# Two-layer transformer on one core: waits dropped and reordered, register loads of the expert blocks gathered

## The chip, the cores and the metric

The kernel runs on one NeuronCore of a Trainium2 chip. Five engines work side by side, each with its own instruction stream: TensorE (PE; its weight loads are shown as PEld), VectorE (DVE), ScalarE (ACT), GpSimd (POOL) and SyncE (SP, which here issues DMAs). They order themselves by semaphores: an instruction may wait until a semaphore has reached a count. The metric is the device time of one execution in microseconds; lower is better.

## What is computed

Two layers in sequence, each an attention and a feed-forward part, each followed by a residual sum and a layer norm over 256 features. There are 1024 tokens (2 sequences of 512).

```python
x = L0_attn_x                                          # (2, 512, 256)
x = _layernorm(x + _L0_attn_ref(x, ...), axis=-1)      # retention, 8 heads of 32, decay mask, group norm, SiLU gate
x = _layernorm(x + _L0_ffn_ref(x, w1, w2, w3), axis=-1)  # ternary weights: hidden = sigmoid(x1) * x2
x = _layernorm(x + _L1_attn_ref(x, ...), axis=-1)      # causal softmax, 16 heads of 16
x = _layernorm(x + _L1_ffn_ref(x, ...), axis=-1)       # shared expert (704) + the best 2 of 8 experts (176 each)

# _L1_ffn_ref
probs = jax.nn.softmax(logits, axis=-1)
rw, sel = jax.lax.top_k(probs, TOP_K)
sh = _silu_and_mul(x @ Ws_gate_up, I_SH) @ Ws_down
shared_out = sh * jax.nn.sigmoid(x @ W_sgate.T)
gu = jnp.einsum('th,ehi->eti', x, We_gate_up)
h = _silu_and_mul(gu, I_MOE)
eo = jnp.einsum('eti,eih->eth', h, We_down)
sparse_out = jnp.einsum('eth,te->th', eo, combine)
```

## The kernel before

Tokens stand in 8 tiles of 128 rows (`NT`), four to a sequence or batch (`TB`, `NB`). Every float32 operand of a big product is kept as a head and a rest in float16, and a product is the sum of three: head by head, head by rest, rest by head. ScalarE writes the head of a result from PSUM, VectorE (or GpSimd) the rest.

The work is cut into steps such as `("bu", j)`. One list, `ORDER`, fixes their order by hand, and each engine goes through the same list (`SCHEDULE`) and issues its own part of each step. `PLACE[step]` holds the PSUM tile of a step (three double tiles `psum_a`, two single ones `psum_b`), the step that used the tile before, and the count that `pe_done` reaches when PE has done the step. `NTH[step]` is how many steps of the kind have come up to here.

PE's part of a step has two kinds of waits: for the data (`pe.wait_ge(hb_rest, j + 1)`), and in `claim(step)` (L587 to L604) for the reader of the PSUM tile's former content. VectorE's part often has `finished(step)`, a wait for PE, and then a wait for ScalarE's head, which ScalarE writes after it has itself waited for PE. `link(...)` on VectorE waits at once for the instruction that it wraps.

Where several waits are written ahead of one instruction, the one written first is carried by the instruction itself, and each further one becomes an instruction of its own (EVENT_SEMAPHORE) ahead of it, on the engine's sequencer.

The last stretch is the sparse expert part. The router (`rt`, `rc`, `rk`) finds two experts for each token, GpSimd scatters the tokens' rows into the DRAM buffer `expert_in`, grouped by expert (`sx`). For each batch VectorE then works out a table (`rb`, L1392 to L1410): the batch's tokens make up to 15 blocks (`BB`) of 128 rows; `blk_r[j]` is the row where block j begins, `blk_u[j]` the place of its expert's weights in `ws`. There are 30 blocks (`NBLK`). Then, for each block:

- SP loads its 128 rows from `expert_in` into one of ten slots `XB` (L542 to L554). It waits at a batch's first block for the scatters (`sent`) and the table (`tabled`), reads the row number into a register for each block (`value_load`, L553) and issues the DMA with it (L554).
- `bi` (VectorE, L1427 to L1440): once for each group of five blocks (`GROUP`), after all five have landed: the targets and weights of their rows.
- `bx` (PE L882): transposes the block; `bu` (PE L885 to L894): reads the weight place (`value_load`, L889), then the product with the gate and up weights at that place; ScalarE tanh (L1103), VectorE L1457 and L1458; `bt` (PE L901): transpose; `bd` (PE L908): the product with the down weights; ScalarE (L1115) scales it, GpSimd (L1537) scatters the rows to `expert_out`.

Between them stand the shared expert (`su`, PE L863, VectorE L1417 and L1418; `sd`, PE L616) and the last tiles of the second attention (`ya`, PE L832, VectorE L1342 and L1343, which write `y`; `ty`, `wo`). At the end `os` and `fin` gather the experts' rows and norm them.

Of the two waits of this step the first is for the data, the second for the buffer:

```python
                    offset[j] = pe.value_load(blk_u[0:1, j:j + 1], min_val=0, max_val=(NE - 1) * REC)
                    pe.wait_ge(xb_rest, j + 1)
                    claim(step)
```

Of the kernel before, what the change touches and what calls it, by code (L numbers as in the profile page):

```python
# [298 lines left out]
def build_two_layers(nc: bass.Bass, xT, x, wqkvg, wo, wqkv1, wsh, wexp, w12, w3, bias_rows, gate_cols,  # L299
# [7 lines left out]
    with ExitStack() as ctx:  # L307
# [110 lines left out]
        blk_u, blk_r, blk_to = (cut([NBLK], u32) for _ in range(3))  # L418
# [10 lines left out]
        OB = sb("block_out", [P, 4, D])  # L429

# [14 lines left out]
        def psum16(step):  # L445
# [36 lines left out]
        routed, counted, placed, rows_clear, tabled = (  # L482
            sem(n) for n in ("routed", "picks_counted", "placed", "rows_cleared", "block_table"))
# [29 lines left out]
        def _(sp):  # L513
# [28 lines left out]
            for g, (a, e) in enumerate(GROUPS):  # L542
                b = a // BB
                if a % BB == 0:
                    for t in range(b * TB, b * TB + TB):
                        sp.wait_ge(sent[t], 32)
                    sp.wait_ge(tabled, 2 * b + 1)
                if g >= 2:
                    sp.wait_ge(targets, g - 1)
                for j in range(a, e):  # L550
                    if j >= 2 * GROUP:
                        sp.wait_ge(pe_done, PLACE[("bx", j - 2 * GROUP)][3])
                    row = sp.value_load(blk_r[0:1, j:j + 1], min_val=0, max_val=(NB * SLOTS - 1) * P)  # L553
                    sp.dma_start(XB[:, j % (2 * GROUP), :], expert_in[bass.ds(row, P), :]).then_inc(block_in_slot[j % (2 * GROUP)], 16)  # L554
# [16 lines left out]
        def _(pe):  # L571
            mm = nc.tensor.matmul


# [6 lines left out]
            def claim(step):  # L581
# [4 lines left out]
                if last[0] == "rb":  # L586
                    pe.wait_ge(tabled, 2 * NTH[last])  # L587
                elif last[0] == "tq":
                    pe.wait_ge(q_up, NTH[last])
                    pe.wait_ge(k_up, NTH[last])  # L590
                elif last[0] == "qk":
                    pe.wait_ge(st_rest, NTH[last])
                    pe.wait_ge(qkv_copied, NTH[last])
                elif last[0] == "pv":
                    pe.wait_ge(yu, NTH[("pv", last[1], last[2], TB - 1)] // TB)
                elif last[0] in ("wo", "dn"):
                    layer = LAYER.get(last[0], last[1])
                    pe.wait_ge(z_ready[layer], NTH[("ln", layer, last[-1])])
                elif last[0] == "tx":
                    pe.wait_ge(x_rest[last[1]], NTH[last])  # L600
                elif last[0] == "ya":
                    pe.wait_ge(y_ready, NTH[("ty", last[1] * TB + last[2])])
                else:
                    pe.wait_ge(reader[last[0]], NTH[last])  # L604
# [24 lines left out]
            offset = {}  # L629
            for step in SCHEDULE:  # L630
# [4 lines left out]
                if kind == "proj":  # L635
                    t = step[1]
                    if t == 0:
                        pe.wait_ge(rest_cut, NTH[("split", 0)])
                    if t == TB:
                        pe.wait_ge(rest_cut, NTH[("split", 3)])  # L640
# [3 lines left out]
                    def weights(k):  # L644
                        if k < KD:
                            pe.wait_ge(rest_cut, NTH[("split", 1 + k)])
                        else:
                            pe.wait_ge(bias_cut, 1)
                            pe.wait_ge(con16_in, 16)
                    ins = cut_product([(ps[:, 0, :], 0), (ps[:, 1, 0:D], 512)], x_tiles(t),  # L650
                                      lambda k, b, c: w[:, b, k, c:c + (D if c else 512)], 0, None if t else weights)
                elif kind == "pg":
                    b = step[1]
                    pe.wait_ge(rest_cut, NTH[("split", 3 if b else 2)])
# [8 lines left out]
                elif kind == "tqk":  # L663
                    t = step[1]
                    pe.wait_ge(rotated, t + 1)
# [3 lines left out]
                elif kind == "sc":  # L669
                    _, t, hf = step  # L670
                    pe.wait_ge(qkT, t + 1)
# [6 lines left out]
                elif kind == "kv":  # L678
                    t = step[1]
                    pe.wait_ge(rotated, t + 1)  # L680
# [4 lines left out]
                elif kind == "ret":  # L685
                    t = step[1]
                    c = t % TB
                    pe.wait_ge(pT, NTH[("sc", t, 1)])
                    if c:
                        pe.wait_ge(state, NTH[("kv", t - 1)])  # L690
                    claim(step)
                    if t == 0:
                        pe.wait_ge(con_in, 16)
# [10 lines left out]
                elif kind == "vr":  # L704
                    t = step[1]
                    pe.wait_ge(ret_copied, t + 1)
# [4 lines left out]
                elif kind == "rx":  # L711
                    t = step[1]
                    pe.wait_ge(rstd_wide, t + 1)
# [3 lines left out]
                elif kind == "ty":  # L717
                    pe.wait_ge(y_ready, NTH[step])
# [3 lines left out]
                elif kind == "wo":  # L722
                    _, layer, t = step
                    pe.wait_ge(y_rest if layer else y0_rest, NTH[step])
                    if layer == 0 and t == 0:
                        pe.wait_ge(rest_cut, NTH[("split", 4)])
# [5 lines left out]
                elif kind == "tx":  # L732
                    _, layer, t = step
                    pe.wait_ge(ln_done[layer], NTH[("ln", layer, t)])
# [3 lines left out]
                elif kind == "gsum":  # L738
                    pe.wait_ge(sums, 3)
                    claim(step)  # L740
                    ins = mm(ps[:, 0:4], ones, gs[:, :], start=True, stop=True)
                elif kind == "up":
                    _, n, m = step
                    rows = P if m < FM - 1 else LAST
                    if m == 0:
                        pe.wait_ge(x_rest[0], NTH[("tx", 0, TB * n + TB - 1)])
                        pe.wait_ge(quant, 3)
# [908 lines left out]
```

## Time and profile before

| | |
|---|---|
| median of 3 runs (lowest, highest) | 446.43 us (441.73, 446.45) |
| the profiled execution, its own time | 447.27 us |
| its span, first to last instruction | 445.5 us |
| mean granted clock of TensorE | 0.932 of full speed |
| busy share of the span: PE, PEld | 80%, 45% |
| DVE, ACT, POOL | 69%, 50%, 40% |
| chain that ended last: PE, DVE, ACT | 39%, 20%, 7% |
| the same: issue, SP's queue | 6%, 4% |

A busy share is an average over the whole span. The chain that ended last is followed back from the last instruction: at each step to what released it, or else to the instruction before it on its engine. "Issue" is time in which the engine waited for nothing that the profile shows; SPq, PEldq or DVEq mark instructions that an engine's sequencer runs. L numbers are lines of the kernel before.

### The profile page before, as it was taken

The page shows a single profiled execution, that of the slowest core. Times are in us where ns is not written, and L with a number is a line of the kernel's source. Part 1 is how long each engine was busy: PE and PEld are TensorE (multiplying, and loading weights), DVE is VectorE, ACT ScalarE, POOL GpSimd, SP SyncE. Part 2 cuts the span into 40 slices and gives each one's busy share as a digit, 9 for nine tenths or more (in the row PEclk, how much of TensorE's full clock was granted, in tenths as well). Part 3 has the DMA queues.
Part 4 walks back from the last instruction along what each step waited for, and adds up shares of the span by engine and source line. Part 5 has one row for each costly group of instructions (what it writes and reads, how often), then busy time and mean ns, then how long its engine had stood idle before and what let it go on. Part 6 is the DMA issues. An engine that isn't in the chain of part 4 may idle for free.

```text
span 445.5 us, 8262 instructions
## 1 busy us (share of the span) xinstructions
PE 357.6 (80%) x2700; PEld 201.9 (45%) x2700; DVE 308.0 (69%) x807; ACT 222.0 (50%) x464; POOL 177.5 (40%) x216
## 2 busy tenths in 40 slices
PE   0877778779797788888787788876999989999890
PEld 0345556544565333343462432333665544455460
DVE  4664587745788973663799857665688786586635
ACT  4594744446255347888731366751424344545410
POOL 3265585455430025433200136741206453435634
PEclk9996998689999999999896688998799999999997
DMA  7999999111001000252100001123001115251241
GB/s 229 332 256 210 215 214 245 45 40 49 0 2 49 0 1 2 55 167 87 47 1 1 0 3 36 61 72 86 24 14 61 61 62 131 86 166 69 75 136 67
DMA packets 25981, 38.53 MB, mean 86 GB/s; under 512 B 2258, under 2 KB 21266, under 8 KB 25938
## 3 DMA queue, kind: packets, MB, share of 16 engines
q1 hardware_dynamic: 23732, 31.93, 28.0%
q0 software_dynamic: 2208, 6.07, 3.8%
q8 instruction: 24, 0.39, 0.4%
q14 instruction: 17, 0.14, 0.1%
HBM read 30.88 MB, written 17.49 MB: 109 GB/s over the span
## 4 chain that ended last, share of the span: by engine, by line
PE 39%; DVE 20%; ACT 7%; issue 6%; SPq 4%; POOL 2%; DMA 2%; POOLq 0%; DVEq 0%; ACTq 0%
DVE arena_mixers L1334 7%; PE psum_a L616 6%; PE psum_a L894 5%; PE psum_a L753 5%; PE psum_a L908 4%; PE psum_a L863 2%; PE psum_b L825 2%; PE psum_b L616 2%; ACT arena_mixers L1064 2%; SPq L553 2%; SPq L554 2%; PE psum_b L765 2%; PE psum_a L815 2%; PE psum_b L882 1%; DMA arena_ffn<-expert_in 1%
## 5 line engine op out<-in xcount | busy, mean ns | idle before, releaser
L1548 POOL TENSOR_TENSOR ln_rstd<-ln_var_eps,minus_half 128x1 f32<-128x1 f32 x32 | 22.0, 686 | 84.2 <-DVE ln_var_eps L1161 84.1
L616 PE MATMUL psum_a<-cut_weights,x_transposed 128*128 128x512 f16 (+1 forms) x210 | 38.4, 332 | 13.9 <-DVE cut_weights L1170 12.6
L1334 DVE TENSOR_REDUCE arena_mixers<-psum_a 128x2 f16<-128x768 f32 (+3 forms) x44 | 47.1, 1126 | 0.9 <-PE psum_a L799 0.7
L1064 ACT ACTIVATE arena_mixers<-psum_a 128x1024 f32<-128x1024 f32 (+2 forms) x48 | 40.6, 885 | 9.7 <-PE psum_a L815 9.5
L1537 POOL DMA_INDIRECT expert_out<-block_out,arena_ffn x30 | 29.4, 981 | 31.0 <-ACT block_out L1115 27.2
L1565 POOL TENSOR_SCALAR_AFFINE_SELECT arena_mixers<-arena_mixers 128x256 f32<-128x256 f32 (+1 forms) x48 | 24.3, 513 | 36.8 <-ACT arena_mixers L1064 36.5
L894 PE MATMUL psum_a<-cut_weights,stage 128*128 x180 | 33.9, 326 | 5.2 <-issue 4.4
L863 PE MATMUL psum_a<-x_transposed,cut_weights 128*128 128x512 f16 (+1 forms) x144 | 34.2, 388 | 0.7 <-ACT arena_mixers L1064 0.4
L616 PEld LDWEIGHTS psum_a<-cut_weights,x_transposed 128*128 128x128 f16 x210 | 19.9, 103 | 29.4 <-DVE cut_weights L1170 13.3
L1553 POOL TENSOR_TENSOR arena_ffn<-arena_ffn 128x512 f16<-128x512 f32 (+1 forms) x12 | 14.0, 1176 | 43.3 <-ACT arena_ffn L1034 43.3
L825 PE MATMUL psum_b<-arena_mixers 128*32 128x512 f32 (+3 forms) x256 | 25.9, 484 | 6.3 <-POOL arena_mixers L1565 4.6
L1170 DVE SCALAR_TENSOR_TENSOR cut_weights<-stage,cut_weights 128x1024 f16<-128x1024 f32 (+3 forms) x21 | 23.9, 1155 | 9.0 <-ACT cut_weights L932 8.9
L908 PE MATMUL psum_a<-cut_weights,stage 128*128 (+1 forms) x180 | 27.8, 273 | 1.8 <-DVE stage L1458 0.8
L894 PEld LDWEIGHTS psum_a<-cut_weights,stage 128*128 128x128 f16 x180 | 16.6, 100 | 18.2 <-issue 11.8
L796 PE MATMUL psum_a<-constants 128*128 128x128 f16 x128 | 15.6, 232 | 10.1 <-DVE arena_mixers L1334 8.7
L753 PE MATMUL psum_a<-x_transposed,arena_ffn 128*128 128x512 f16 (+1 forms) x96 | 23.7, 401 | 0.0
L1115 ACT ACTIVATE block_out<-psum_a,arena_ffn 128x256 f32<-128x256 f32 x30 | 14.2, 473 | 16.1 <-PE psum_a L908 16.1
L863 PEld LDWEIGHTS psum_a<-x_transposed,cut_weights 128*128 128x128 f16 (+1 forms) x144 | 13.9, 102 | 17.2 <-issue 1.9
L932 ACT ACTIVATE cut_weights<-stage 128x1024 f16<-128x1024 f32 (+4 forms) x21 | 18.1, 896 | 6.8 <-DVE stage L1140 3.5
L1103 ACT ACTIVATE stage<-psum_a 128x176 f32<-128x176 f32 x30 | 9.5, 316 | 23.7 <-PE psum_a L894 23.7
L815 PE MATMUL psum_a<-arena_mixers 64*128 64x512 f16 (+3 forms) x128 | 16.4, 322 | 4.7 <-ACT arena_mixers L1064 2.4
L1532 POOL TENSOR_TENSOR arena_ffn<-arena_ffn 128x512 f16<-128x512 f32 (+1 forms) x12 | 13.8, 1156 | 15.6 <-ACT arena_ffn L1089 15.3
(251 smaller groups left out, 839.0 us busy)
## 6 DMA issues: line engine op xcount, KB each, us to landing
expert_in<-in_row_init SPq DMA_DIRECT2D x1, 10140.0 KB, 53.2
stage<-in_wexp SPq DMA_DIRECT2D x9, 512.0 KB, 3.5
arena_ffn<-expert_in SPq DMA_DIRECT2D x30, 130.0 KB, 2.1
stage<-in_wsh SPq DMA_DIRECT2D x5, 437.0 KB, 12.3
arena_mixers<-expert_out SPq DMA_DIRECT2D x16, 128.0 KB, 2.6
arena_ffn<-in_w SPq DMA_DIRECT2D x1, 1408.0 KB, 6.9
stage<-in_xT SPq DMA_DIRECT2D x2, 512.0 KB, 4.3
stage<-in_wqkvg SPq DMA_DIRECT2D x2, 512.0 KB, 5.4
```

What stands on the lines that cost most here:

```text
L616: ins = mm(dst, lhs[k][a], rhs(k, b, col), start=(k == 0 and a == 0 and b == 0), stop=(bias_at is None and k == n - 1 and a == 1))
L753: ins = mm(ps[0:rows, gu, :], w, XT[:, a, k, n * TB * P:(n + 1) * TB * P], start=(k == 0 and a == 0), stop=(k == KD - 1 and a == 1))
L815: ins = mm(out_of[:, h % 2, h // 2, 0:(TB - j) * P], KT[r:r + 64, p, j * P:(j + 1) * P], QT[r:r + 64, p, j * P:TB * P], start=True, stop=True)
L825: ins = mm(ps[32 * s:32 * s + 32, j * P:TB * P], V[:, b * TB + j, 4 * g + s, :], PE1[:, j % 2, s, 0:(TB - j) * P], start=(j == 0), stop=(j ...
L863: ins = mm(ps[0:rows, gu, :], w[:, a, k, at:at + rows], XT[:, c, k, b * TB * P:(b + 1) * TB * P], start=(k == 0 and a == 0 and c == 0), st ...
L894: ins = mm(ps[:, 0:2 * FE], XBT[:, j % DEEP, a, k, :], ws[:, c, bass.ds(offset[j] + k * 2 * FE, 2 * FE)], start=(k == 0 and a == 0 and c = ...
L908: ins = mm(ps[:, 0:D], HBT[0:rows, j % DEEP, a, k, :], ws[0:rows, c, bass.ds(offset[j] + KD * 2 * FE + k * D, D)], start=(k == 0 and a == ...
L1064: ins = nc.scalar.activation(heads, by_row_tile(ps, se_heads(j))[:, :, :, 0:w], ACT.Exp, scale=1.0 / 16)
L1170: v.scalar_tensor_tensor(rest, src, SA if PIECES[i][0] == "xT" else SW, head, ALU.mult, ALU.subtract).then_inc(rest_cut, 1)
L1334: v.tensor_reduce(ST[:, i, 0, h0:h0 + n_h, 48].rearrange("p (h s) -> p s h", s=2), by_row_tile(ps, n_h)[:, :, :, 0:(i + 1) * P], AX.X, ALU ...
L1537: g_.indirect_dma_start(expert_out[:, :], bass.IndirectOffsetOnAxis(ap=blk_to[:, j:j + 1], axis=0), OB[:, j % 4, :], None).then_inc(return ...
L1565: g_.affine_select(out=part, in_=part, compare_op=ALU.is_ge, fill=0.0, base=0, pattern=[[0, se_heads(j)], [1, P]], channel_multiplier=-1). ...
```

## The change

It does five things.

1. PE's waits go through a function `wait` that leaves out a wait for a count that PE has already waited for. In the steps `up`, `tq`, `se`, `rt`, `sd`, `bx`, `bu`, `bt` and `bd` the claim is written ahead of the data's wait.
2. SP reads the 15 row numbers of a batch with one load into 15 registers, ahead of its waits for the scatters.
3. PE reads the 15 weight places of a batch with one load, at the batch's first `bu`. At each `bu` the addresses of the four up weights and the four down weights of the block are computed ahead of the step's waits. `blk_r` and `blk_u` get an array of their own with 16 places for a batch.
4. On VectorE and ScalarE waits that follow from another wait are dropped (`finished` where the head is waited for; one of two semaphores; a wait that only the first of several steps needs), and of two that stay, the order is turned in some places. The five waits of `bi` are written from the last block to the first.
5. VectorE no longer waits for its own layer norm, state sum and pick count at once; the layer norm's wait is written two tiles later, where its buffer is written again.

```diff
-        blk_u, blk_r, blk_to = (cut([NBLK], u32) for _ in range(3))
+        blk_to = cut([NBLK], u32)
+        blk_u, blk_r = (sb(f"block_{what}", [P, NB, BB + 1], u32) for what in ("weights", "rows"))
...
                 if a % BB == 0:
+                    sp.wait_ge(tabled, 2 * b + 1)
+                    regs = [sp.alloc_register(f"row{b}_{j}") for j in range(BB)]
+                    sp.load(regs, blk_r[0:1, b, 0:BB])
+                    rows = [sp.snap(reg, donate=True, min_val=0, max_val=(NB * SLOTS - 1) * P) for reg in regs]
                     for t in range(b * TB, b * TB + TB):
                         sp.wait_ge(sent[t], 32)
-                    sp.wait_ge(tabled, 2 * b + 1)
...
-                    row = sp.value_load(blk_r[0:1, j:j + 1], min_val=0, max_val=(NB * SLOTS - 1) * P)
-                    sp.dma_start(XB[:, j % (2 * GROUP), :], expert_in[bass.ds(row, P), :]).then_inc(block_in_slot[j % (2 * GROUP)], 16)
+                    sp.dma_start(XB[:, j % (2 * GROUP), :], expert_in[bass.ds(rows[j % BB], P), :]).then_inc(block_in_slot[j % (2 * GROUP)], 16)
...
+            known = {}
+            def wait(signal, count):
+                if known.get(signal.name, 0) < count:
+                    known[signal.name] = count
+                    pe.wait_ge(signal, count)
...
+            def of_expert(rows, half, j, first, n):
+                return ws[0:rows, half, first:first + (NE - 1) * REC + n][:, bass.ds(offset[j], n)]
...
                 elif kind == "se":
-                    pe.wait_ge(q_max, NTH[("tm", b, TB - 1)])
-                    claim(step)
+                    claim(step)
+                    wait(q_max, NTH[("tm", b, TB - 1)])
...
                     if j % BB == 0:
-                        pe.wait_ge(tabled, 2 * (j // BB) + 2)
-                    offset[j] = pe.value_load(blk_u[0:1, j:j + 1], min_val=0, max_val=(NE - 1) * REC)
-                    pe.wait_ge(xb_rest, j + 1)
-                    claim(step)
+                        b = j // BB
+                        wait(tabled, 2 * b + 2)
+                        regs = [pe.alloc_register(f"weights{b}_{i}") for i in range(BB)]
+                        pe.load(regs, blk_u[0:1, b, 0:BB])
+                        for i in range(BB):
+                            offset[j + i] = pe.snap(regs[i], donate=True, min_val=0, max_val=(NE - 1) * REC)
+                    up = [[of_expert(P, c, j, k * 2 * FE, 2 * FE) for c in range(2)] for k in range(KD)]
+                    down[j] = [[of_expert(rows, c, j, KD * 2 * FE + k * D, D) for c in range(2)]
+                               for k, rows in ((0, P), (1, FE - P))]
+                    for weights in up + down[j]:
+                        for w in weights:
+                            pe.lower_ap(w)
+                    claim(step)
+                    wait(xb_rest, j + 1)
...
-                            ins = mm(ps[:, 0:2 * FE], XBT[:, j % DEEP, a, k, :], ws[:, c, bass.ds(offset[j] + k * 2 * FE, 2 * FE)],
+                            ins = mm(ps[:, 0:2 * FE], XBT[:, j % DEEP, a, k, :], up[k][c],
...
                 elif kind == "bd":
-                    pe.wait_ge(hb_rest, j + 1)
-                    claim(step)
+                    claim(step)
+                    wait(hb_rest, j + 1)
...
-                            ins = mm(ps[:, 0:D], HBT[0:rows, j % DEEP, a, k, :],
-                                     ws[0:rows, c, bass.ds(offset[j] + KD * 2 * FE + k * D, D)],
+                            ins = mm(ps[:, 0:D], HBT[0:rows, j % DEEP, a, k, :], down[j][k][c],
...
                 elif kind == "ln":
                     v.tensor_scalar(X[:, t, 0:D], Z[:, r, :], mv[:, r, 0:1], rstd[:, r:r + 1],
                                     ALU.subtract, ALU.mult).then_inc(ln_done[layer], 1)
-                    dve.wait_ge(ln_done[layer], n)
                 elif kind == "tx":
-                    finished(step)
                     dve.wait_ge(x_head[step[1]], n)
...
-                    for j in range(a, e):
+                    for j in reversed(range(a, e)):
                         dve.wait_ge(block_in_slot[j % (2 * GROUP)], 16 * (j // (2 * GROUP) + 1))
...
                 elif kind == "bx":
-                    finished(step)
                     dve.wait_ge(xb_head, j + 1)
...
                 elif kind == "bu":
-                    finished(step)
                     dve.wait_ge(blk_tanh, j + 1)
-                    if j >= DEEP:
-                        dve.wait_ge(pe_done, PLACE[("bt", j - DEEP)][3])
```

## Rows read from the trace of the kernel before

**Rows 1.** Busy us by stretch: PE, PEld, DVE, ACT, POOL; then clock.

```profile
317.00:343.00 26.00, 23.34 (x186) 16.00 (x183) 22.86 (x97) 9.49 (x32) 8.44 (x10) 1.00 0.10 32
...
380.00:425.00 45.00, 40.56 (x271) 23.86 (x269) 30.97 (x96) 23.79 (x68) 23.34 (x27) 1.00 0.31 98
```

**Rows 2.** The chain that ended last, 286 to 330 us: start, us, what.

```profile
292.44 0.47 SPq L553
...
293.43 0.35 SPq L554
...
294.28 0.05 issue
...
303.79 2.16 DMA arena_ffn<-expert_in
...
309.33 0.43 DVE y L1343
```

**Rows 3.** PE's instructions in order of time: start, us, what, idle before.

```profile
304.84 1.07 PE L894 MATMUL psum_a<-cut_weights,stage 128*128 x6
...
309.90 0.66 PE L882 MATMUL psum_b<-constants,arena_ffn 128*128 128x128 f32 x2 [4.00 <-DVE y L1343]
310.78 1.94 PE L894 MATMUL psum_a<-cut_weights,stage 128*128 x6 [0.22 <-issue]
...
321.32 1.07 PE L894 MATMUL psum_a<-cut_weights,stage 128*128 x6 [0.23 <-DVE y L1343]
```

**Rows 4.** Busy time by stretch behind the gap.

```profile
306.00:310.00 4.00, 0.10 (x1) 0.13 (x2) 3.66 (x13) 0.78 (x2) 1.15 (x1) 0.94 0.36 97
310.00:313.00 3.00, 2.78 (x11) 1.63 (x12) 2.15 (x6) 0.63 (x2) 0.00 (x0) 0.50 0.17 44
313.00:316.00 3.00, 3.00 (x14) 2.04 (x13) 1.62 (x6) 1.36 (x5) 0.00 (x0) 0.50 0.00 0
```

**Rows 5.** The chain by line, 310 to 365 and 380 to 426; one piece.

```profile
by line: PE psum_a L894 22.2%; PE psum_a L616 11.9%; PE psum_b L616 10.2%; PE psum_a L908 8.6%; issue 6.6%; PE psum_a L863 4.7%; PE psum_b L882 4.3%; PE psum_a L901 2.6%; DVE stage L1445 2.5%; PE psum_b L721 1.6%; DVE y L1343 1.6%; DVE y_tr
...
339.74 0.43 issue
...
by line: PE psum_a L908 27.8%; PE psum_a L894 22.8%; issue 10.1%; PE psum_b L901 5.7%; PE psum_b L882 3.8%; DVE stage L1464 3.1%; DVE arena_ffn L1434 2.8%; DVE stage L1457 2.6%; ACT stage L1107 2.1%; ACT block_out L1115 2.1%; DVE stage L145
```

**Rows 6.** SP's lines L553 and L554: duration ns min/median/max; who waited.

```profile
L553 SPq TENSOR_LOAD <-arena_ffn x30: 266/276/466, 292.4 to 390.4; - x30
L553 SPq FUSED_REGOPS  x30: 152/152/180, 292.9 to 390.7; - x30
L553 SPq SEQ_ASSERT  x30: 18/18/33, 293.2 to 390.9; - x30
...
  PE psum_a L882: 1.4, 2
```

**Rows 7.** The same for PE's lines L889 and L894.

```profile
L889 PEldq TENSOR_LOAD <-arena_ffn x30: 296/302/557, 300.3 to 418.4; - x30
...
L894 PEldq FUSED_REGOPS  x120: 42/46/51, 301.3 to 419.8; - x120
```

**Rows 8.** The chain, pieces between release and start, on DVE and PE.

```profile
337.51 0.05 issue
...
355.64 0.03 issue
355.67 0.02 DVEq L1415
355.69 0.04 issue
...
358.53 0.14 issue
...
361.41 0.02 issue
```

**Rows 9.** DVE in order of time: targets of blocks 20 to 24.

```profile
379.25 0.16 DVE L1433 TENSOR_TENSOR arena_ffn<-arena_ffn 128x5 f32<-128x5 f32 x1 [0.74 <-DMA arena_ffn<-expert_in]
```

More of the change, by code:

```diff
@@ L664, in _ @@
                     t = step[1]
-                    pe.wait_ge(rotated, t + 1)
+                    wait(rotated, t + 1)
                     claim(step)
@@ L670, in _ @@
                     _, t, hf = step
-                    pe.wait_ge(qkT, t + 1)
+                    wait(qkT, t + 1)
                     claim(step)
@@ L679, in _ @@
                     t = step[1]
-                    pe.wait_ge(rotated, t + 1)
+                    wait(rotated, t + 1)
                     claim(step)
@@ L717, in _ @@
                 elif kind == "ty":
-                    pe.wait_ge(y_ready, NTH[step])
+                    wait(y_ready, NTH[step])
                     claim(step)
@@ L723, in _ @@
                     _, layer, t = step
-                    pe.wait_ge(y_rest if layer else y0_rest, NTH[step])
+                    wait(y_rest if layer else y0_rest, NTH[step])
                     if layer == 0 and t == 0:
-                        pe.wait_ge(rest_cut, NTH[("split", 4)])
+                        wait(rest_cut, NTH[("split", 4)])
                     claim(step)
@@ L733, in _ @@
                     _, layer, t = step
-                    pe.wait_ge(ln_done[layer], NTH[("ln", layer, t)])
+                    wait(ln_done[layer], NTH[("ln", layer, t)])
                     claim(step)
@@ L738, in _ @@
                 elif kind == "gsum":
-                    pe.wait_ge(sums, 3)
+                    wait(sums, 3)
                     claim(step)
@@ L761, in _ @@
                         if t % TB == 0:
-                            pe.wait_ge(h_rest, NTH[("cut", t // TB, m)])
-                            pe.wait_ge(h_head, NTH[("cut", t // TB, m)])
+                            wait(h_rest, NTH[("cut", t // TB, m)])
                         for a in range(2):
@@ L841, in _ @@
                     t = step[1]
-                    pe.wait_ge(routed, t + 1)
+                    wait(routed, t + 1)
                     claim(step)
@@ L1148, in norm_input @@
                     finished(step)
-                if layer == 0:
+                if layer == 0 and t % TB == 0:
                     dve.wait_ge(x_in[t // TB], 16)
+                if layer < 3:
+                    if n > 2:
+                        dve.wait_ge(ln_done[layer], n - 2)
+                    elif layer == 2:
+                        dve.wait_ge(ln_done[0], NT - 2 + n)
                 if layer < 3:
```

143 lines of the change are left out of this document (67 added, 76 removed).

## Prediction

> **What bounds the kernel now.** I read the busy shares of the page, then the chain that ended last, cut into stretches, then the queue of SP and PE's timeline where the chain passes through them. The page shows no engine at its limit over the whole span, so the question is who stands for whom in each stretch. In the expert stretch DVE and PE take turns: from 317 to 343 us DVE is busy 22.86 of 26 us, from 380 to 425 us PE is busy 40.56 of 45 us and DVE only 30.97 [rows 1]. What PE gains in the first of these is mostly DVE's to grant; in the second it is PE's own.
>
> The one large standstill is the turn into the expert blocks. When the block table of batch 0 (DVE L1408) is ready, the chain goes into SP's queue at 292.44 us and stays there: load a row number, issue a load of a block, ten times, the first issue at 293.43 and the tenth at 303.79 us, which is 1.15 us a block [rows 2]. The tenth block lands 2.16 us later. DVE computes the targets of blocks 5 to 9 only then, and the two y tiles queued behind that on DVE are what PE waits for: 4.00 us of idle before the transpose at 309.90 [rows 3]. After that gap the granted clock is 0.50 (the 1.2 GHz level) from 310 to 313 us [rows 4], and six expert matmuls take 1.94 us, where the same six take 1.07 us at 321.32 [rows 3].
>
> The rest is spread thin: in the chain, "issue" (an engine waits for nothing that the profile shows) is 6.6% of 310 to 365 us and 10.1% of 380 to 426 us [rows 5], that is 3.6 and 4.6 us, largely single pieces of 0.2 to 0.5 us ahead of an expert product.
>
> **(a) One load of 15 row numbers on SP.** Removed for each block: the load 276 ns, its bounds 152 ns, the check 18 ns [rows 6], 446 ns in all, and with each a gap of some 50 ns [rows 2], 150 ns. Of the pitch of 1.15 us, 0.55 us a block remains. Added once: a load of 15 numbers. No row shows one; it costs no less than the first single load here, 0.47 us [rows 2], and no more than 15 of 276 ns, 4.1 us. It is one instruction that reads 60 bytes in a row, nearer to one load than to fifteen: I take 1.0 us. The four waits for the scatters now stand behind it, 0.3 us, since their data came before the table. I take the new form to carry its bounds without a run-time check (a rival below prices it with one).
> First issue 292.44 + 1.0 + 0.3 = 293.75, tenth 293.75 + 9 x 0.55 = 298.7 us instead of 303.79: 5.1 us earlier (5.6 to 2.0 by the bounds). From the tenth landing (305.95) to the end of y (309.76) DVE took 3.8 us; with the landing at 300.9, y is there at 304.7. PE's product of block 0 starts at 304.84, 1.07 us for its first six matmuls [rows 3], so y is no longer late: the 4.00 us go. PE also waited 1.4 us for blocks 1 and 2 [rows 6]; of that 0.6 us is left as a gain after the later first block. **a = 4.6 us** (1.7 to 5.2). Late next is PE itself, with the products of block 0.
>
> **(b) The clock behind the gap.** Without the 4 us of idle I expect the clock to stay up. From 310 to 316 us PE works at half rate all but 0.2 us; at full rate that could save up to 2.9 us, or nothing if DVE then sets the pace. DVE is idle for 0.85 of 310 to 313 [rows 4], so there is room for part. **b = 1.8 us** (0 to 2.9).
>
> **(c) PE's register work.** Each block's up product begins with a load (302 ns) [rows 7], its bounds and the check (as on SP, 170 ns), then four address computations of 46 ns between the matmuls; the down product has four more [rows 7]. All of it runs on PE's sequencer, and the first address carries the wait for the block's data, so the sequencer stands there and cannot run ahead. Removed: about 0.5 us of instructions, some 0.9 us with the gaps between them, 28 times of 30. Remaining: eight addresses per block, now written ahead of the waits, 8 x 46 = 0.37 us, or less where they are fused. What of it was on the path is "issue" in the chain: at 339.74 it is 0.43 us ahead of one up product [rows 5]. Gross, the chain has 8.2 us of issue in the two stretches; none of it returns if DVE or the data are late next, all of it if PE is alone. From 317 to 343 us DVE leaves 3.1 us of idle, from 380 on 14 us, so I take a little over half: **c = 4.5 us** (1 to 8). What is late next there is DVE's and ScalarE's turn between up and down product.
> The two gathered loads on PE (before blocks 0 and 15) cost 1 us each, up to 4.5. The first runs while 12 shared products are queued, the second takes the place of a single load; I cost them at nothing, and at the upper bound at 3 us once.
> The Trainium skill (Advanced Engine Details and Errata, Engine Queue Depths) gives TensorE a queue of 64 instructions. By that rule the sequencer's work would run far ahead and cost nothing, so c would be 0 and the sum 439; the 0.43 us at 339.74 speak against it, because a wait on a register instruction stops the run-ahead. It stands as a rival.
>
> **(d) Order and number of waits.** The first-written wait rides on the instruction, the others become semaphore instructions ahead of it. Where the late one is such an instruction on DVE, release to start takes 0.03 + 0.02 + 0.04 = 0.09 us (355.64, ahead of L1417), where it rides 0.02 us (361.41) [rows 8]. On PE it is 0.14 us (358.53) against 0.05 (337.51) [rows 8]. So 0.07 and 0.09 us for each late wait that moves. On DVE the many "product done" waits go whose truth ScalarE's signal implies, and also the waits of DVE for its own layer norm. On PE the buffer's release is now written first (scores, expert steps, down products). Only those on the chain count; most starts follow a busy engine, which hides a semaphore instruction entirely, at a price of 0.07 to 0.09 us where that cover goes. Some 15 on the chain: **d = 1.2 us** (0 to 4). The added layer-norm waits (two tiles back) are long met; behind them on DVE only the product's own evacuation is queued. ScalarE's reorderings concern early waits: 0.
>
> **(e) Batch 1.** The same SP queue costs DVE only 0.74 us before L1433 at 379.25 [rows 9], since PE has shared products to run. Ten loads in 6.3 instead of 11.3 us remove it: **e = 0.5 us** (0 to 0.7). Blocks 25 to 29 wait for PE's slots, not for SP: 0.
>
> Sum: 4.6 + 1.8 + 4.5 + 1.2 + 0.5 = 12.6 us. The profiled execution took 447.27 us (its span is 445.5), 0.8 more than the median 446.43 of the runs: 447.27 - 12.6 = 434.7, less 0.7 for that, **434.0 us**.
>
> **Rivals.**
> *PE's sequencer work is hidden, or DVE takes its place at once.* For it: DVE's 22.86 of 26 us; against it: the issue pieces on the chain. c falls away: 434 + 4.5 = 438.5 us.
> *The gather is as dear as what it replaces:* the load costs 4.1 us and the checks stay, or nearly. Then a is 1.7 or less, b is 0 since PE still stands 3 us, and PE's second load costs 3: 447.3 - 1.7 - 4.5 - 1.2 + 3, about 442 us. For it: each single load costs 276 ns for four bytes; against it: it is one instruction.
> *The late wait lands on the wrong side (slower).* In 192 PE steps (30 each of four expert kinds, 48 scores, 24 others) the data's wait is now the separate instruction. If data, and not the buffer, is the later one in three quarters of them, each costs 0.09 us and the sequencer stands there instead of computing addresses: +13 us, and c and d go: 447.3 - 6.9 + 13 = 453 us. It outweighs a, b and e from 77 such steps on. Against it: PE's longest wait, 4.00 us for y [rows 3], is for a buffer. For it: nothing orders data and buffer the same way in every step.
> *More than summed:* c and b whole and d at 4, 426 us or less.
>
> **How the numbers follow.** Forecast (430 to 438) 0.52, hidden sequencer work 0.15, dear gather 0.13, slower 0.10, more than summed 0.10. About 1% (4.5 us) is what a measurement here can tell from no change. Faster by over 1% (under 442): 0.52 + 0.15 + 0.10 and half of the dear gather, 0.83; within 1%: 0.07; slower: 0.10. The range leaves out the slower case and the lower half of the last: 426 to 443 us.
>
> **What would show it.** (a) SP's ten issues at a pitch near 0.55 us, one load of each batch, PE's idle before its fourth block transpose under 0.5 us. (b) A granted clock of 1.0 from 306 to 312 us. (c) No load and check per block on PE's sequencer, issue in the chain of the last 45 us under 2.5 us. (d) Fewer semaphore instructions on DVE and PE, starts 0.02 to 0.05 us after the late release. (e) No wait for a DMA before the last target computations. The prediction is wrong if PE still stands for y, if DVE's idle in 380 to 425 us closes while PE's opens, or if a load of 15 takes 3 us or more.

## The result and the profile after

The changed kernel takes 426.12 us (median of 10 runs, 425.22 to 431.39), the kernel before 445.87 us beside it (10 runs, 441.73 to 447.13). The ratio is 0.9596, 95% interval [0.9553, 0.9638]: 4.0% faster, 18.0 us of 445.87 (the medians differ by 19.75). The forecast was 434.0 us in a range of 426 to 443. The time stands 0.12 us inside the end of that range, which is luck, and outside the 430 to 438 of the forecast's own case; it came nearest to the case "more than summed". So the direction was right and the size was not: 12.6 us were summed and 15.5 to 18 came (two later comparisons gave 0.9645 and 0.9651, below).

The page of the changed kernel; its own time is 428.17 us:

```profile
span 426.4 us, 7510 instructions
...
PE 348.4 (82%) x2700; PEld 198.5 (47%) x2700; DVE 305.6 (72%) x807; ACT 222.2 (52%) x464; POOL 178.6 (42%) x216
...
PE 45%; DVE 28%; ACT 11%; issue 6%; POOL 5%; DMA 2%; SPq 1%; POOLq 0%; DVEq 0%; ACTq 0%
```

752 instructions are gone, all of them sequencer work (the counts of the five engines above are those of before): PE's separate semaphore instructions fall from 376 to 124, VectorE's from 266 to 97, PE's register operations from 270 to 120.

The turn into the expert blocks, in the chain that ended last (start, us, what); it answers to [rows 2]:

```profile
287.83 0.18 DVE block_weights L1428
288.02 1.31 SPq L548
...
289.67 0.35 SPq L557
...
290.20 0.34 SPq L557
...
294.34 2.49 DMA arena_ffn<-expert_in
296.86 0.18 DVE arena_ffn L1450
...
298.52 0.42 DVE y L1362
...
299.14 0.42 DVE y L1362
```

SP now issues its first block 1.65 us after the chain enters its queue and the tenth 6.32 us after it; before it was 0.99 and 11.35 us. The two y tiles are there 11.5 us after it (17.3 before), and the block transpose that had waited 4.00 us for them [rows 3] follows its product without a pause (PE in order of time):

```profile
298.80 1.07 PE L918 MATMUL psum_a<-cut_weights,stage 128*128 x6
299.71 0.38 PE L896 MATMUL psum_b<-constants,arena_ffn 128*128 128x128 f32 x2
300.15 1.07 PE L918 MATMUL psum_a<-cut_weights,stage 128*128 x6
301.05 0.38 PE L736 MATMUL psum_b<-constants,y 128*128 128x128 f32 x2
301.81 1.07 PE L918 MATMUL psum_a<-cut_weights,stage 128*128 x6 [0.38 <-DVE stage L1471]
```

The first blocks still come late for PE. Ahead of their transposes it stands for 1.16 and 0.36 us, where it stood for 0.69 and 0.67 us before (after first, then before):

```profile
291.92 0.41 PE L896 MATMUL psum_b<-constants,arena_ffn 128*128 128x128 f32 x2 [1.16 <-DMA arena_ffn<-expert_in]
293.16 0.41 PE L896 MATMUL psum_a<-constants,arena_ffn 128*128 128x128 f32 x2 [0.36 <-DMA arena_ffn<-expert_in]
```
```profile
296.69 0.44 PE L882 MATMUL psum_a<-constants,arena_ffn 128*128 128x128 f32 x2 [0.69 <-DMA arena_ffn<-expert_in]
297.79 0.44 PE L882 MATMUL psum_a<-constants,arena_ffn 128*128 128x128 f32 x2 [0.67 <-DMA arena_ffn<-expert_in]
```

Busy time by stretch (PE, PEld, DVE, ACT, POOL; then clock), which answers to [rows 1] and [rows 4]:

```profile
298.00:324.00 26.00, 24.15 (x188) 16.59 (x185) 23.17 (x93) 10.26 (x31) 6.06 (x7) 1.00 0.11 32
361.60:406.60 45.00, 43.42 (x292) 25.55 (x291) 32.80 (x103) 25.57 (x73) 25.81 (x29) 1.00 0.31 101
...
300.00:303.00 3.00, 2.57 (x17) 1.50 (x16) 2.90 (x9) 1.71 (x6) 1.15 (x1) 1.00 0.17 44
303.00:306.00 3.00, 2.84 (x23) 2.16 (x21) 2.63 (x10) 1.72 (x6) 0.09 (x1) 1.00 0.18 50
```

Behind the turn the clock is now 1.00 (the 2.4 GHz level), where it was 0.50 for six microseconds after PE had stood still. In the last long stretch PE works 43.42 of 45 us instead of 40.56. "Issue" in the chain of that stretch falls from 10.1% [rows 5] to 2.4%, 1.1 us of 46:

```profile
by line: PE psum_a L932 30.7%; PE psum_a L918 21.6%; PE psum_b L925 7.3%; PE psum_a L878 6.0%; PE psum_b L896 4.3%; DVE stage L1476 3.2%; DVE stage L1471 2.8%; DVE stage L1470 2.6%; PE psum_a L626 2.6%; issue 2.4%; ACT block_out L1132 2.1%;
```

The loads and the address computations (duration ns, min/median/max), which answer to [rows 6] and [rows 7]:

```profile
L548 SPq TENSOR_LOAD <-block_rows x2: 1473/1528/1583, 287.7 to 350.6; - x2
...
L557 SPq FUSED_REGOPS  x30: 37/37/51, 289.5 to 373.8; - x30
...
L905 PEldq TENSOR_LOAD <-block_weights x2: 1584/1687/1790, 295.4 to 363.6; - x2
...
L913 PEldq FUSED_REGOPS  x120: 69/74/79, 297.2 to 399.6; - x120
```

**How the runs are compared.** Executions of one and the same kernel differ by up to 2%, and the granted clock with them. A ratio leaves out executions over 1.5% above the fastest of their kernel, so it can differ from the quotient of the medians (e9: 0.989 beside 0.992), and "us off" is the ratio's share of the median before. Beside the whole times I divided every trace at the same four instructions: the start of the row numbers of batch 0's table (DVE L1408 in the kernel before, 292.16 us), of the second output product's bias matmul behind the turn (PE L623, 323.10 us), of PE's last matmul (433.97 us) and of the last instruction of all (441.56 us). The stretches between them are called the turn, the expert part and the tail. Us in each, one profiled execution for each kernel:

```
kernel            to the table   turn   expert part   tail
before                  292.16  30.94        110.87   7.59
e1_sp                   289.59  24.11        110.52   7.39
e2_pe                   291.25  31.33        107.66   7.40
e3_waits                284.52  28.11        107.85   7.55
e5_pe_waits             292.56  27.44        108.50   7.51
e6_other_waits          287.19  29.10        110.46   7.87
e8_fewer_only           288.42  29.43        108.48   7.44
e9_order_only           288.75  27.79        110.18   7.40
after                   287.54  22.75        104.56   7.55
again                   290.05  23.04        104.66   7.54
after_third             284.77  22.59        104.40   7.55
e4_data_first           290.68  22.82        104.63   7.56
e4_again                293.77  22.86        104.43   7.55
v_split                 285.32  21.61        104.94   7.55
```

The expert part repeats to 0.3 us in executions of the changed kernel (104.40, 104.56, 104.66); the kernel before has one profile only. All kernels but that one have the two small arrays of the change: e1, e6 and e9, which keep PE's old register work and all of its old waits, take 110.18 to 110.52 us there, so 0.4 to 0.7 us below 110.87 can be the arrays, or scatter. The stretch up to the table repeats far less well: 284.8 to 290.1 for the changed kernel. The kernel before took 441.42 us beside e1, e2, e3 and e4_data_first, 442.24 beside e5, e6, again and v_split, and 442.81 beside e8, e9, e4_again and after_third.

### The profile page after: what moved, and what is told of

Read it like the earlier page. It is cut to its first block, busy times and chain, and to the rows that moved or that the text cites. A ratio compares the mean times of both kernels' runs of the same rounds, so it can differ in the third digit from the quotient of the medians.

```text
span 426.4 us, 7510 instructions
## 1 busy us (share of the span) xinstructions
PE 348.4 (82%) x2700; PEld 198.5 (47%) x2700; DVE 305.6 (72%) x807; ACT 222.2 (52%) x464; POOL 178.6 (42%) x216
## 4 chain that ended last, share of the span: by engine, by line
PE 45%; DVE 28%; ACT 11%; issue 6%; POOL 5%; DMA 2%; SPq 1%; POOLq 0%; DVEq 0%; ACTq 0%
DVE arena_mixers L1353 8%; PE psum_a L626 8%; PE psum_a L769 5%; PE psum_a L932 5%; PE psum_a L878 4%; PE psum_a L918 4%; ACT arena_mixers L1083 2%; PE psum_b L626 2%; PE psum_b L840 2%; PE psum_b L780 2%; DVE cut_weights L1196 2%; ACT cut_weights L954 2%; DVE ln_stats L1185 1%; POOL arena_mixers L1524 1%; PE psum_a L675 1%
## 5 line engine op out<-in xcount | busy, mean ns | idle before, releaser
L1560 POOL TENSOR_TENSOR ln_rstd<-ln_var_eps,minus_half 128x1 f32<-128x1 f32 x32 | 22.6, 705 | 72.5 <-DVE ln_var_eps L1187 72.4
L1549 POOL DMA_INDIRECT expert_out<-block_out,arena_ffn x30 | 29.4, 979 | 26.3 <-ACT block_out L1132 22.6
L878 PE MATMUL psum_a<-x_transposed,cut_weights 128*128 128x512 f16 (+1 forms) x144 | 33.1, 379 | 0.7 <-ACT arena_mixers L1083 0.6
L918 PE MATMUL psum_a<-cut_weights,stage 128*128 x180 | 31.6, 314 | 0.8 <-DVE stage L1471 0.4
L840 PE MATMUL psum_b<-arena_mixers 128*32 128x512 f32 (+3 forms) x256 | 23.9, 451 | 7.1 <-POOL arena_mixers L1577 5.4
L1132 ACT ACTIVATE block_out<-psum_a,arena_ffn 128x256 f32<-128x256 f32 x30 | 14.2, 474 | 15.1 <-PE psum_a L932 15.1
L918 PEld LDWEIGHTS psum_a<-cut_weights,stage 128*128 128x128 f16 x180 | 16.0, 98 | 11.5 <-issue 2.7
L932 PEld LDWEIGHTS psum_a<-cut_weights,stage 128*128 128x128 f16 (+1 forms) x180 | 14.0, 96 | 11.9 <-issue 7.4
L1293 DVE TENSOR_SCALAR residual<-z,ln_mean_var,ln_rstd 128x256 f32<-128x256 f32 x32 | 14.2, 451 | 6.9 <-POOL ln_rstd L1560 6.9
```

What stands on the lines that cost most here:

```text
L840: ins = mm(ps[32 * s:32 * s + 32, j * P:TB * P], V[:, b * TB + j, 4 * g + s, :], PE1[:, j % 2, s, 0:(TB - j) * P], start=(j == 0), stop=(j ...
L878: ins = mm(ps[0:rows, gu, :], w[:, a, k, at:at + rows], XT[:, c, k, b * TB * P:(b + 1) * TB * P], start=(k == 0 and a == 0 and c == 0), st ...
L918: ins = mm(ps[:, 0:2 * FE], XBT[:, j % DEEP, a, k, :], up[k][c], start=(k == 0 and a == 0 and c == 0), stop=(k == KD - 1 and a == 1))
L932: ins = mm(ps[:, 0:D], HBT[0:rows, j % DEEP, a, k, :], down[j][k][c], start=(k == 0 and a == 0 and c == 0), stop=(k == 1 and a == 1))
L1549: g_.indirect_dma_start(expert_out[:, :], bass.IndirectOffsetOnAxis(ap=blk_to[:, j:j + 1], axis=0), OB[:, j % 4, :], None).then_inc(return ...
```

## The experiments

**e1_sp: SP's gathered load alone.** The kernel before with these lines (and the two small arrays):

```diff
+                    regs = [sp.alloc_register(f"row{b}_{j}") for j in range(BB)]
+                    sp.load(regs, blk_r[0:1, b, 0:BB])
...
-                    row = sp.value_load(blk_r[0:1, j:j + 1], min_val=0, max_val=(NB * SLOTS - 1) * P)
```

> The kernel before with the one load of 15 row numbers on SP alone (and the two small arrays moved). Sum of the prediction: a + b + e = 6.9 us faster than before, so about 439.0 us, with PE's 4.0 us of idle ahead of the transpose in the turn gone and the clock at 1.0 behind it. Rival (the turn gives up to 8 us, since the two profiles differ by 4.8 us when the block table is ready and by 12.9 us at 310 us of the changed one): 8.0 us, 437.9. Rival (without cheaper PE work DVE or PE takes it back): under 4 us, above 442.

Measured: 436.80 us, ratio 0.9884 [0.9828, 0.994], 5.1 us off, with the 6.9 us expected inside the interval. PE's gap is gone and the clock holds (PE in order of time):

```profile
300.88 1.07 PE L897 MATMUL psum_a<-cut_weights,stage 128*128 x6
302.40 0.41 PE L885 MATMUL psum_b<-constants,arena_ffn 128*128 128x128 f32 x2 [0.45 <-DVE y L1346]
303.37 1.07 PE L897 MATMUL psum_a<-cut_weights,stage 128*128 x6 [0.56 <-issue]
```

The turn takes 24.11 us, 6.8 less than before; the expert part gains 0.35 us. VectorE's wait for a DMA ahead of the last targets, 0.74 us in [rows 9], is gone here and in the changed kernel. In the seven kernels without the gathered load the turn takes 27.4 to 31.3 us, mean 29.2, and each shows low clock somewhere in it; in the six with the changed kernel's form of it 22.6 to 24.1, mean 23.0, and none does. So the load and the clock behind it are worth 6.1 us on average over kernels that differ in other parts too; what the clock gives of that wasn't measured apart from the load.

**e2_pe: PE's register work alone.**

```diff
                     if j % BB == 0:
...
-                    offset[j] = pe.value_load(blk_u[0:1, j:j + 1], min_val=0, max_val=(NE - 1) * REC)
+                        pe.load(regs, blk_u[0:1, b, 0:BB])
...
+                            pe.lower_ap(w)
                     pe.wait_ge(xb_rest, j + 1)
                     claim(step)
```

> The kernel before with PE's register work alone: one load of 15 weight places at a batch's first up product, and the eight addresses of a block ahead of the step's two waits, those in their old order. Sum of the prediction: c = 4.5 us, so about 441.4 us. Rival (PE's sequencer work is hidden, or DVE takes its place): 0 to 1 us, 445 us or more. The turn into the expert blocks stays as before, 4 us of PE idle.

Measured: 439.35 us, ratio 0.9935 [0.989, 0.9981], 2.9 us off. The expert part falls by 3.2 us, the turn stays, with a gap as in [rows 3] and the same slow products (PE in order of time):

```profile
304.13 1.07 PE L910 MATMUL psum_a<-cut_weights,stage 128*128 x6
310.01 0.66 PE L888 MATMUL psum_b<-constants,arena_ffn 128*128 128x128 f32 x2 [4.81 <-DVE y L1358]
310.66 1.92 PE L910 MATMUL psum_a<-cut_weights,stage 128*128 x6
```

**e3_waits: all waits, no register work.** The changed kernel with SP's and PE's loads and addresses as before.

> The changed kernel with both register parts undone (SP and PE load one number for each block, addresses between the matmuls): waits and their order alone. Sum of the prediction: d = 1.2 us, so about 444.7 us. Rival (what was missing in the sum lies here: the 3.5 us that the changed kernel gains from 249 to 276 us, where its granted clock is 1.0 and that of before 0.5 to 0.8, come from the waits, and so does part of 365 to 425 us): 5 to 8 us, 438 to 441. Rival (that clock differs by chance between two executions): then the router stretch of this run shows either level.

Measured: 435.15 us, ratio 0.9857 [0.9805, 0.991], 6.3 us off, five times the forecast for this part. The expert part falls by 3.0 us. The next four kernels take it apart.

**e5_pe_waits and e6_other_waits: PE's waits alone, and those of the other engines alone.**

> The kernel before with PE's waits alone changed (repeated waits left out, claim ahead of the data). e3, with all waits changed, took 6.3 us off. If PE's many separate semaphore instructions carry that (376 became 124): 4 to 5 us faster than before. If VectorE's do (266 became 97): under 1.5 us.

> The kernel before with the waits of VectorE, ScalarE and GpSimd alone changed, PE's stream as before. If VectorE's waits carry the 6.3 us of e3: 4 to 5 us faster than before. If PE's do: under 1.5 us. Both halves at 3 us each would say that the two add up.

Measured: e5 439.63 us, 0.9945 [0.9907, 0.9983]; e6 441.64 us, 0.9988 [0.9949, 1.0027]. In the expert part PE's waits give 2.4 us and the others 0.4, no more than e1 and e9 show without them. On the whole times the two add up to 3.0 us, where e3 has 6.3; each of these is uncertain by some 2 us, so the halves of the expert part are the surer reading. Ahead of the table it is the others (VectorE's, ScalarE's and GpSimd's, which no run takes apart): the stretch that in the kernel before runs from 112.79 to 149.17 us takes 36.28 to 36.38 us in the six kernels with VectorE's old waits and 35.90 to 35.99 in the eight with the new ones, and the one from 250.03 to 262.62 us takes 11.2 to 12.6 and 10.3 to 10.8. In the first the clock is 1.00 in all fourteen; in the second it is 0.67 to 0.85 in the six and 0.86 to 0.95 in the eight, so part of that difference is the clock's.

**e8_fewer_only and e9_order_only: what of PE's waits it is.** e8 leaves repeated waits out (`wait`, in all steps), with the data first; as the changed kernel does, it also leaves out two waits that another one implies (`h_head`, `sh_head`). e9 writes the claim first in the nine kinds and keeps every wait. In both, the two waits for data in `tq` stand the other way round. The down product in each:

```diff
-                    pe.wait_ge(hb_rest, j + 1)
+                    wait(hb_rest, j + 1)
                     claim(step)
```
```diff
-                    pe.wait_ge(hb_rest, j + 1)
                     claim(step)
+                    pe.wait_ge(hb_rest, j + 1)
```

> The kernel before with PE's repeated waits left out and nothing else: the data's wait stays ahead of the claim. From the block table to the end e5 (fewer and reordered) stands 2.4 us below the kernel before in the two stretches behind the turn (110.87 to 108.50 us from matmul 2000 to 2699). If the number of separate semaphore instructions on PE carries that: 108.3 to 108.8 here, and 2 to 3 us off the whole. If the order carries it: 110.5 to 111.0, and under 1 us off the whole.

> The kernel before with PE's claim written ahead of the data's wait in the nine kinds and every repeated wait kept. If the order carries e5's gain (the prediction's step d): 108.3 to 108.8 us from matmul 2000 to 2699, 2 to 3 us off the whole. If the number does: 110.5 to 111.0 us, under 1 us. If the late wait is on the wrong side in most steps (the slower rival): above 112 us.

Measured: e8 437.31 us, 0.9886 [0.9844, 0.9928]; e9 439.33 us, 0.989 [0.9851, 0.9928]. The whole times don't tell the two apart; the expert part does. e8 takes 108.48 us there, what e5 takes with both (108.50), e9 110.18, next to the 110.46 to 110.87 of the kernels with PE's old waits and old register work. PE's waits show why. Time that PE stood ahead of the experts' up product for nothing but its own sequencer (us in total, times, longest), in the kernel before, e9, e8 and e2, one fence each:

```profile
PE psum_a L894 <- issue: 4.4, 14, 0.6
```
```profile
PE psum_a L901 <- issue: 4.3, 11, 0.7
```
```profile
PE psum_a L901 <- issue: 2.0, 6, 0.5
```
```profile
PE psum_a L910 <- issue: 1.0, 4, 0.3
```

The order leaves it (4.3), fewer waits halve it (2.0), the register work takes most of it (1.0), and with both, in the changed kernel, the row is gone. In the expert part PE has 129 separate semaphore instructions before and 35 in e8 and after. Each of the 129 took 51 ns and none longer, so each wait had been met when PE's sequencer came to it. Most are the `claim` of L604 (duration ns, min/median/max, whole span):

```profile
L604 PEldq EVENT_SEMAPHORE  x274: 51/51/82, 29.1 to 429.8; - x137
```

The 2.4 us that PE's idle time ahead of the up product loses in e8, and the 3.4 in e2, are close to what their expert parts lose (2.4 and 3.2).

**e4_data_first, twice, and the changed kernel twice more.** e4_again is e4_data_first once more, `again` and after_third are the changed kernel; e4_again and after_third ran side by side. e4_data_first is the changed kernel with the data's wait first again in the nine kinds:

```diff
-                    claim(step)
-                    wait(hb_rest, j + 1)
+                    wait(hb_rest, j + 1)
+                    claim(step)
```

> The changed kernel with the data's wait written ahead of the claim again in the steps up, tq, se, rt, sd, bx, bu, bt and bd; dropped waits stay dropped. If the order of the two carries most of d and more: 2 to 4 us slower than the changed kernel, 428 to 430. If the number of waits counts and not their order: within 0.5 us of 426.1. If the claim first is the wrong side for PE: up to 2 us faster than the changed kernel, 424.

> The changed kernel once more, beside the others of this call on their chip. If its 19.7 us hold, the ratio to before is 0.96. In the one look at e4 the expert stretches were as fast as in the changed kernel and the difference lay ahead of the router, where the granted clock differs between executions: if that is chance, this kernel's times spread over 425 to 432 us with the clock, like e4's, and its profiled stretch from the last matmul of batch 0's attention scores to the end agrees with the first profile to 0.5 us. If the claim written first does matter, it stands clear of e4, at 426 with one execution in ten above 430.

> The changed kernel with the data's wait first again, now beside the changed kernel itself. If order matters: 4 to 5 us slower than the changed kernel beside it, as the medians of two calls differ. If that was the granted clock ahead of the router, which differs between executions: the two ratios to before agree within their intervals, and from matmul 2000 to 2699 both take 104.6 us.

> The changed kernel beside the three others. Ratio to before 0.96 to 0.965 as in the two calls before; 104.6 us from matmul 2000 to 2699, no low clock between the block table and the last sums.

Measured: e4_data_first 431.09 us, 0.9736 [0.9675, 0.9797]; e4_again 429.66 us, 0.9688 [0.9633, 0.9743]; again 426.71 us, 0.9645 [0.9593, 0.9697]; after_third 426.56 us, 0.9651 [0.9604, 0.9698]. From the table on the two forms agree (turn 22.82 and 22.86 against 22.59 to 23.04, expert part 104.63 and 104.43 against 104.40 to 104.66), so the order is worth nothing there. The whole times of e4 are higher both times, by 4.4 us of the medians (e4_data_first against again, beside different runs of the kernel before) and 3.1 us (side by side), with intervals of the ratio that overlap. What differs lies ahead of the table and goes with the clock, and that differs between two executions of the changed kernel as well. Nearly the same work ahead of the table, in `again` and in `after_third` (columns as above):

```profile
268.00:274.00 6.00, 5.59 (x47) 1.91 (x46) 4.68 (x32) 4.30 (x10) 4.31 (x7) 0.72 0.14 47
```
```profile
264.70:270.70 6.00, 5.59 (x54) 1.98 (x46) 5.41 (x33) 4.32 (x12) 4.82 (x7) 1.00 0.14 47
```

At a like clock the two forms take a like time: an execution of e4 at a mean clock of 0.946 took 427.36 us, one of the changed kernel (again) 428.18. Whether the order makes the lower clock likelier there stays open: alone (e9, 0.989 of the kernel before) it lowered the whole time, and on top of fewer waits (e5, 0.9945, against e8, 0.9886, with intervals that overlap) it raised it.

**v_split: beyond the changed kernel.** SP loads 4 row numbers, issues four blocks, then loads 11; the targets of blocks 5 to 9 stand behind the two y tiles in `ORDER`.

```diff
-bi bi pv pv ya:b1 ya:b0 su:a1 bu:a0 sh
+bi pv pv ya:b1 ya:b0 bi su:a1 bu:a0 sh
...
+                    sp.load(regs, blk_r[0:1, b, 0:4])
...
+                    if j % BB == 4:
+                        sp.load(regs, blk_r[0:1, b, 4:BB])
```

> The changed kernel, with SP's load of 15 row numbers split into one of 4 and, after four issues, one of 11, and with the targets of blocks 5 to 9 put behind the two y tiles in the fixed order. One load of 15 takes 1.58 us; if the time goes with the count, the load of 4 takes some 0.5 us, the first block lands 1.1 us earlier, and PE's idle of 1.16 us ahead of the first transpose goes: up to 1.5 us faster than the changed kernel. If the load's time is mostly fixed, or VectorE's work behind it sets the pace (it is busy nearly throughout from 294 to 312 us): no difference, within 0.5 us.

Measured: 425.61 us, 0.9652 [0.9597, 0.9706], not to be told from the changed kernel. The loads went with the count (SP's two lines: duration ns, min/median/max):

```profile
L548 SPq TENSOR_LOAD <-block_rows x2: 385/446/506, 285.5 to 347.2; - x2
...
L557 SPq TENSOR_LOAD <-block_rows x2: 1163/1166/1170, 288.3 to 350.5; - x2
```

PE's 1.16 us of idle ahead of the first transpose is gone. The turn is 1.2 us shorter than the mean of the three profiles of the changed kernel (21.61 against 22.79) and the expert part 0.4 us longer; 0.8 us in one profile is less than the whole times can show.

## Why the prediction was right and wrong

```
term                       forecast   measured
a + b (turn)                    6.4   6.1 (mean 29.2 to 23.0; e1 alone against before 6.8)
c (PE's register work)          4.5   3.2 (e2, expert part)
d (waits)                       1.2   up to 4.5 (e3: 3.0 in the expert part; up to 1.5 ahead of the table)
e (batch 1)                     0.5   0.35 or less (e1, expert part)
sum                            12.6   up to 14.2
```

**(a), (b).** The main steps held: ten issues at a pitch of 0.52 us (forecast 0.55), the tenth 6.32 us after the chain enters SP's queue (6.26 by the sum), no gap, and a clock of 1.00. The load was dearer than the 1.0 us taken, at 1.58 us, and the waits behind it cheaper. Two things missed. The 0.6 us that was to be left of PE's wait for the first blocks did not come: PE stands 1.52 us there now and stood 1.4 before, since the load ahead of the first issue brings block 0 later. And I named PE as the next to be late. VectorE is: it works 2.90 of 3 us behind the turn, and PE waits for L1471. The rival "the gather is as dear" falls, since 1.58 us is far from 4.1.

**(c).** The mechanism held, the size was 1.3 us too large. The idle time that PE's own sequencer causes ahead of the up product fell from 4.4 to 1.0 us in e2. The addresses came out as four operations of 74 ns for a block instead of eight of 46, and batch 0 gave little: 0.65 us of the 3.2 came up to the point that is 369.57 us in the kernel before, 2.55 behind it. VectorE, busy 23.17 of 26 us in batch 0 of the changed kernel, is the likely reason, which no run shows: with the waits changed as well, 1.9 us came there. The two gathered loads on PE, 1.79 and 1.58 us, ran while PE had products queued, at no cost, as taken. The rival that PE's sequencer work is hidden falls too. The Trainium skill gives TensorE a queue of 64 instructions (Advanced Engine Details and Errata, Engine Queue Depths); by that rule, as the prediction read it, e2 and e8 should have gained nothing, and they gained 3.2 and 2.4 us in the expert part, so that queue didn't hide the sequencer's work here.

**(d) is the step that failed.** It priced the waits by the late ones that move, some 15 on the chain at 0.07 to 0.09 us each, and took a semaphore instruction behind a busy engine to be hidden entirely, so that leaving out waits long met was worth nothing by itself. The runs show the reverse on PE: the order gave nothing that repeats in the expert part (e9 against before 0.7 us, e4 against the changed kernel 0.0), and leaving out the met waits gave 2.4 us (e8; 1.7 to 2.0 against e1, e6 and e9). The cover that I named, a busy engine, isn't there for PE's sequencer: its loads, its addresses and its met waits stand in one queue ahead of the matmuls, and 94 instructions of 51 ns, 4.8 us, are of the same order as the register work that I did count. Up to 1.5 us more lies ahead of the table, where I had put no term at all: 0.4 us and some 0.8 us in the two stretches shown with e6, of which only the 0.4 is clear of the clock, and perhaps 0.3 us in the stretch from 197.5 to 238.4 us of before, which takes 40.88 us there, 40.56 in e3 and 40.57 after, but 40.88 in e6 and 40.86 in e4_again. The first two go with the changed waits of VectorE, ScalarE and GpSimd; how they act there was not tried apart.

**(e).** The wait went, as forecast. That it gave 0.35 us isn't shown: e6 and e9, which keep SP's old loads and a wait there, are 0.4 and 0.7 us shorter than before in the expert part.

**The slower rival** wanted 77 steps in which the data comes late and waits behind the claim. e9 has that order with every wait kept and is not slower from the table on (turn 27.79, expert part 110.18 us), so it falls.

**What is left.** The parts sum to at most 14.2 us, near the 12.6 in part by luck, as (c) was taken 1.3 us too large and (d) some 3 too small; three comparisons of the changed kernel give 15.5, 15.7 and 18.0 with some 2 us of uncertainty each. In the expert part the parts add up: 0.35 + 3.2 + 3.0 = 6.6, and the changed kernel shows 6.3; what the two moved arrays give stands in each of the three. In the turn they may overlap: e3 takes 2.8 us less there without any gather, but that lies inside the 27.4 to 31.3 us of the kernels without it. The two profiles differ by 14.5 us from the table on and by 4.6 ahead of it. Of the 4.6 up to 1.5 repeat (above); what is left, 3 us, I put down to the clock, which up to the table was 0.92 in the kernel before and 0.94 after. The other executions bear this out: the changed kernel and e4 reach the table at 284.77 us with a clock of 0.95, 287.54 with 0.94, 290.05 with 0.93, 290.68 with 0.92 and 293.77 with 0.89, and the kernel before at 292.16 with 0.92, which is 1.5 us behind e4 at that clock. It wasn't isolated, since the clock can't be held.

## What to carry to other kernels

A wait that is already met wasn't free here on PE, whose sequencer also loads registers and computes addresses: count the instructions ahead of the critical one, whatever they wait for, and leave out those that an earlier wait implies. Of two waits, count them first and order them second. A loop that reads one number and issues one DMA is cheap to unroll into one load of all numbers, and a split load brings the first transfer forward, by 1.1 us here, though the whole time didn't show it.

## What the runs showed of the hardware

A load of several registers from one row goes with their count, not with the instruction: 0.39 to 0.51 us for 4, 1.17 for 11, 1.38 to 1.79 for 15, so about 0.09 to 0.13 us each, against 0.28 us for a single one. The Trainium skill states about 200 ns for each register of such a load from HBM (Runtime: NRT & Kernel Launch, Instruction fetch mechanics). By that 15 would take an estimated 3.0 us, and here, from an array on chip, it was about half. A wait that is an instruction of its own took PE's sequencer 51 ns though it had been met (129 times in the expert part of the kernel before). Nor had I expected that one and the same program would meet the low clock at different places in each execution: three profiles of the changed kernel reach the block table at 284.8, 287.5 and 290.1 us, and agree within 0.3 us in the expert part.
